# Feed-forward of the last layer: row scaling on ScalarE, two small operations per scale, twelve steps written out

**Trace summary.** One profiled execution on the slowest core, in us unless ns is written; L12 is line 12 of the kernel. 1 busy time (PEld: TensorE's weight loads), 2 busy tenths in 40 slices (PEclk: granted clock), 3 DMA queues, 4 the chain that ended last, 5 costly groups with the idle time before them and its releaser, 6 DMA issues. The chain is left out here.

```text
span 1713.4 us, 32785 instructions
## 1 busy us (share of the span) xinstructions
PE 1466.5 (86%) x11594; PEld 1282.4 (75%) x11594; DVE 975.7 (57%) x2436; ACT 635.9 (37%) x1409; POOL 417.5 (24%) x651
## 2 busy tenths in 40 slices
PE   5789998399987999999997299999999968984665
PEld 3466665389976788888886299999999957863554
DVE  4576663311214676666665655555555537866996
ACT  1233333021113544445442144444444413334553
POOL 2011101133304434434332110000010036730222
PEclk8699999699998999999999599999999989996888
DMA  7646330585410000000000445144436322100000
GB/s 150 111 82 118 64 51 14 201 286 167 135 40 25 8 8 20 20 14 20 8 1 19 157 170 174 46 153 171 168 105 245 105 80 68 51 6 1 13 12 25
DMA packets 99470, 141.93 MB, mean 83 GB/s; under 512 B 10208, under 2 KB 83424, under 8 KB 99232
## 3 DMA queue, kind: packets, MB, share of 16 engines
q1 hardware_dynamic: 81968, 111.92, 22.4%
q0 software_dynamic: 6368, 18.62, 3.8%
q10 hardware_dynamic: 11024, 9.97, 1.9%
HBM read 113.22 MB, written 14.42 MB: 74 GB/s over the span
## 5 line engine op out<-in xcount | busy, mean ns | idle before, releaser
L1795 PE MATMUL f_ph<-f_xgT,f_w 128*128 128x128 f32 x2496 | 287.5, 276 | 1.4 <-ACT f_xgT L1829 1.4
L1795 PEld LDWEIGHTS f_ph<-f_xgT,f_w 128*128 128x128 f32 x2496 | 284.2, 193 | 2.4 <-issue 1.3
L987 ACT ACTIVATE a_work<-a_ps,a_bias 128x128 f32<-128x128 f32 (+1 forms) x256 | 104.1, 419 | 172.1 <-issue 87.0
L1876 DVE TENSOR_TENSOR f_w_low<-f_w,f_w_high 128x2048 fp32r<-128x2048 f32 x39 | 89.4, 2292 | 103.7 <-ACT f_w_high L1835 103.7
L1187 POOL TENSOR_TENSOR a_work<-a_work,a_recip 128x256 f32<-128x256 f32 (+1 forms) x128 | 103.2, 827 | 147.0 <-DVE a_recip L1106 145.9
L1770 POOL DMA_INDIRECT f_xg<-normed_x,order x39 | 37.0, 950 | 350.2 <-PE f_px L1784 338.2
L574 DVE CUSTOM_DVE_ANT_0 a_shut_s<-a_ps,a_neg 128x256 f32<-128x256 f32 x256 | 93.0, 419 | 43.9 <-PE a_ps L253 43.5
L486 ACT ACTIVATE a_pT<-a_ps 128x1024 f32<-128x1024 f32 x64 | 65.5, 1024 | 122.2 <-PE a_ps L253 122.2
L1835 ACT ACTIVATE f_w_high<-f_w 128x2048 fp32r<-128x2048 f32 x39 | 74.5, 1910 | 85.3 <-DVE f_yg L1888 85.3
L1111 DVE TENSOR_TENSOR a_qk<-a_ps,a_qk 128x512 fp32r<-128x512 f32 x64 | 44.3, 691 | 96.6 <-ACT a_qk L1004 96.6
L1603 PEld LDWEIGHTS f_ph<-f_xgT,f_w 128*128 128x128 f32 x736 | 87.1, 195 | 6.7 <-issue 3.6
(11 more groups left out here) (335 smaller groups left out, 3466.3 us busy)
## 6 DMA issues: line engine op xcount, KB each, us to landing
f_w<-in_f_w SPq DMA_DIRECT2D x70, 1024.0 KB, 7.5
sorted_y<-f_yg ACTq DMA_DIRECT2D x62, 128.0 KB, 1.7
a_qs<-a_part SPq DMA_DIRECT2D x48, 128.0 KB, 4.3
a_ks<-a_part SPq DMA_DIRECT2D x42, 128.0 KB, 6.2
normed_x<-a_xn SPq DMA_DIRECT2D x16, 256.0 KB, 2.1
x<-in_x SPq DMA_DIRECT2D x8, 256.0 KB, 6.5
a_mask<-in_mask SPq DMA_DIRECT2D x8, 256.0 KB, 6.4
a_maskT<-in_maskT SPq DMA_DIRECT2D x8, 256.0 KB, 6.5
```

Source lines behind the costliest of these rows:

```text
L987: act.activation(prob[:, s, i, t * P:(P if t == 0 else TRI)], ps[:, SB + 2 * s + i, t * S:(t * S + P * (t + 1))], ACT.Exp, bias=bias[:, s, ...
L1795: mm = pe.matmul(ph[:, q, n, f * P:(f + 1) * P], w[:, s, k, (q * FQ + f) * P:(q * FQ + f + 1) * P], xgT[:, s, k, :], start=(k == 0), stop= ...
L1876: dve.tensor_tensor(w2_parts[1][:, s, :, :], w2[:, s, :, :], w2_parts[0][:, s, :, :], ALU.subtract).then_inc(w2_low, 1)
```

**Timings so far.**

| what | us |
|---|---|
| median of 3 runs (1707.17 to 1718.41) | 1709.68 |
| the profiled execution | 1715.31 |
| its span in the profile | 1713.4 |
| TensorE busy in the span | 1466.5 |
| VectorE busy | 975.7 |
| ScalarE busy | 635.9 |
| GpSimd busy | 417.5 |
| from the feed-forward's first operation (1552.51) to the end of its last residual (1708.99) | 156.5 |

**Task.**

```python
def act_quant(x):
    scale = 127.0 / jnp.clip(jnp.max(jnp.abs(x), axis=-1, keepdims=True), 1e-05)
    return jnp.clip(jnp.round(x * scale), -128, 127) / scale

def bit_linear(x, w):
    xq = x + jax.lax.stop_gradient(act_quant(x) - x)
    wq = w + jax.lax.stop_gradient(weight_quant(w) - w)
    return jnp.einsum('bsd,hd->bsh', xq, wq)
...
h = bit_linear(x, w1)
h = depthwise_conv1d(h.transpose(0, 2, 1), conv_w, conv_b)
h = h.transpose(0, 2, 1)
h = jax.nn.silu(h)
return bit_linear(h, w2)
...
x = x + _L3_ffn_ref(_layernorm(x, axis=-1), L3_ffn_w1, L3_ffn_conv_w, L3_ffn_conv_b, L3_ffn_w2)
```

**Patch.**

1. The scaling of a turned tile (128x1024, out of PSUM) that VectorE did is now an activation on ScalarE (`scaled`).
2. A scale takes two operations after its maximum (a clamp with a division by 127, and a reciprocal) where it took four; the last product of the tile's scale, `sqr`, is made by GpSimd, ahead of its rounding of the tile.
3. All twelve steps are written out; there is no hardware loop, and waits compare with constants. The stores to the output are written out too.
4. Within a step the parts have other places. A batch's second SiLU, and the scaling, rounding and so on of its second tile, stand in the next step.

The diff is cut to its core. Left out are lines in which only `pair` and `upto(pair, ...)` give way to plain numbers.

```diff
-        amax, amaxc, rec, qs, qr = (sb(n, [P, TB]) for n in ("amax", "amaxc", "rec", "qs", "qr"))
+        amax, qs, qr = (sb(n, [P, TB]) for n in ("amax", "qs", "qr"))
...
-        sax, saxc, srec, sqs, sqr = (sb(n, [P, TB]) for n in ("sax", "saxc", "srec", "sqs", "sqr"))
+        sax, sunit, sqs, sqr = (sb(n, [P, TB]) for n in ("sax", "sunit", "sqs", "sqr"))
...
-        def every_step(engine, step):
-
-            for n in range(4):
-                step(0, n)
-            with engine.Fori(0, (B - 4) // 2) as pair:
-                step(pair, 4)
-                step(pair, 5)
-            for n in range(B, B + 4):
-                step(0, n)
 
...
-        def upto(pair, i, of=1):
-
-            return pair * (2 * of) + (i + 1)
-
         @block.sync
         def _(sp):
-            with sp.Fori(0, B) as b:
-                sp.wait_ge(resid_done, 2 * b + 2)
-                sp.dma_start(out[bass.ds(b, 1)].rearrange("b (t p) d -> p (b t) d", p=P), x[:, bass.ds(b * TB, TB), :]
-                             ).then_inc(stored, 16)
+            for b in range(B):
+                sp.wait_ge(resid_done, TB * (b + 1))
+                sp.dma_start(out[b].rearrange("(t p) d -> p t d", p=P), x[:, b * TB:(b + 1) * TB, :]).then_inc(stored, 16)
             sp.wait_ge(stored, 16 * B)
 
...
-            def token_scale(pair, b, k):
+            def token_scale(b, k):
 
                 if k == 0:
-                    dve.wait_ge(xn_done, upto(pair, 2 * b + 1, 2))
+                    dve.wait_ge(xn_done, 2 * b + 2)
                     ins = dve.tensor_reduce(amax[:, :], xn[:, :, :], AX.X, ALU.max, apply_absolute_value=True)
                 else:
-                    dve.wait_ge(prep, upto(pair, 5 * b + k - 1, 5))
+                    dve.wait_ge(prep, 3 * b + k)
                 if k == 1:
-                    ins = dve.tensor_scalar(amaxc[:, :], amax[:, :], 1e-5, None, ALU.max)
+                    ins = dve.tensor_scalar(qr[:, :], amax[:, :], 1e-5, 1.0 / 127.0, ALU.max, ALU.mult)
                 if k == 2:
-                    ins = dve.reciprocal(rec[:, :], amaxc[:, :])
-                if k == 3:
-                    ins = dve.tensor_scalar(qs[:, :], rec[:, :], 127.0, None, ALU.mult)
-                if k == 4:
-                    ins = dve.tensor_scalar(qr[:, :], amaxc[:, :], 1.0 / 127.0, None, ALU.mult)
+                    ins = dve.reciprocal(qs[:, :], qr[:, :])
                 ins.then_inc(prep, 1)
 
...
-            def tile_scale(pair, b, t, k):
+            def tile_scale(b, t, k):
 
                 i = TB * b + t
                 c = slice(t, t + 1)
                 if k == 0:
-                    dve.wait_ge(s_turned, upto(pair, i, TB))
+                    dve.wait_ge(s_turned, i + 1)
                     dve.tensor_reduce(sax[:, c], pn[:, :], AX.X, ALU.max, apply_absolute_value=True
                                       ).then_inc(red_done, 1)
                     return
-                dve.wait_ge(red_done, upto(pair, 5 * i + k - 1, 5 * TB))
+                dve.wait_ge(red_done, 3 * i + k)
                 if k == 1:
-                    dve.tensor_scalar(saxc[:, c], sax[:, c], 1e-5, None, ALU.max).then_inc(red_done, 1)
+                    if i >= TB:
+                        dve.wait_ge(sqr_done, i - TB + 1)
+                    dve.tensor_scalar(sunit[:, c], sax[:, c], 1e-5, 1.0 / 127.0, ALU.max, ALU.mult).then_inc(red_done, 1)
                 if k == 2:
-                    dve.reciprocal(srec[:, c], saxc[:, c]).then_inc(red_done, 1)
-                if k == 3:
-                    dve.tensor_scalar(sqs[:, c], srec[:, c], 127.0, None, ALU.mult).then_inc(red_done, 1)
-                if k == 4:
                     if i >= TB:
-                        dve.wait_ge(resid_done, upto(pair, i - TB, TB))
-                    dve.tensor_scalar(sqr[:, c], saxc[:, c], 1.0 / 127.0, unit[:, 1:2], ALU.mult, ALU.mult
-                                      ).then_inc(red_done, 1)
-                if k == 5:
-                    if i >= TB:
-                        dve.wait_ge(sq_done, upto(pair, i - TB, TB))
-                    dve.tensor_scalar(s1[:, t, :], pn[:, :], sqs[:, c], MAGIC, ALU.mult, ALU.add).then_inc(s1_done, 1)
-
...
+                    dve.reciprocal(sqs[:, c], sunit[:, c]).then_inc(red_done, 1)
+
+            def residual(b, t):
+                xs = x[:, b * TB + t, :]
+                dve.wait_ge(o_ready, TB * b + t + 1)
+                dve.wait_ge(sqr_done, TB * b + t + 1)
                 dve.scalar_tensor_tensor(out=xs, in0=po[:, 0:D], scalar=sqr[:, t:t + 1], in1=xs,
                                          op0=ALU.mult, op1=ALU.add).then_inc(resid_done, 1)
 
-            def step(pair, n):
+            def step(n):
 
                 new, turn, hid, end, last = (is_batch(n - i) for i in range(5))
-                for place in range(2 * FT + 2):
-                    if turn and place < TB:
-                        unrounded(pair, n - 1, place)
-                    if end and 3 <= place < 9:
-                        tile_scale(pair, n - 3, 0, place - 3)
-                    if hid and place < 2 * FT:
-                        (first_tap, last_tap)[place % 2](pair, n - 2, place // 2)
-                    if end and place >= 12:
-                        tile_scale(pair, n - 3, 1, place - 12)
-                    if last and place in (3, 8):
-                        residual(pair, n - 4, (3, 8).index(place))
+                for place in range(2 * FT):
+                    if last and place < 3:
+                        tile_scale(n - 4, 1, place)
+                    if turn and place in (3, 4):
+                        unrounded(n - 1, place - 3)
                     if new and place in (5, 6):
-                        norm(pair, n, place - 5)
-                    if turn and place == 7:
-                        low_part(pair, n - 1)
-                    if new and place in (9, 10, 12, 14, 16):
-                        token_scale(pair, n, (9, 10, 12, 14, 16).index(place))
-
-            every_step(dve, step)
+                        norm(n, place - 5)
+                    if last and place in (6, 15):
+                        residual(n - 4, (6, 15).index(place))
+                    if new and place in (7, 9, 11):
+                        token_scale(n, (7, 9, 11).index(place))
+                    if end and 8 <= place < 11:
+                        tile_scale(n - 3, 0, place - 8)
+                    if turn and place == 12:
+                        low_part(n - 1)
+                    if hid:
+                        (first_tap, last_tap)[place % 2](n - 2, place // 2)
+
+            for n in range(B + 4):
+                step(n)
 
         @block.scalar
...
-            def turned_back(pair, b, t):
+            def scaled(b, t):
                 i = TB * b + t
-                act.wait_ge(q_turned, upto(pair, i, TB))
+                act.wait_ge(red_done, 3 * i + 3)
                 if i >= TB:
-                    act.wait_ge(o_ready, upto(pair, i - TB, TB))
+                    act.wait_ge(sq_done, i - TB + 1)
+                act.activation(s1[:, t, :], pn[:, :], ACT.Identity, bias=magic[:, 0:1], scale=sqs[:, t:t + 1]
+                               ).then_inc(s1_done, 1)
+
+            def turned_back(b, t):
+                i = TB * b + t
+                act.wait_ge(q_turned, i + 1)
+                if i >= TB:
+                    act.wait_ge(o_ready, i - TB + 1)
                 act.activation(sqT[:, t, :, :], pb[:, :, :], ACT.Copy).then_inc(sqT_out, 1)
 
-            def step(pair, n):
+            def step(n):
                 new, turn, hid, end, last = (is_batch(n - i) for i in range(5))
                 for f in range(FT):
-                    if last and f == 3:
-                        turned_back(pair, n - 4, 1)
                     if hid:
-                        middle_tap(pair, n - 2, f)
-                    if turn and f == 3:
-                        high_part(pair, n - 1)
-                    if hid and f % 4 == 3:
-                        silu(pair, n - 2, f // 4)
-                    if end and f == 7:
-                        turned_back(pair, n - 3, 0)
-                if new:
-                    rounded(pair, n)
-
-            every_step(act, step)
+                        middle_tap(n - 2, f)
+                    if last and f == 0:
+                        turned_back(n - 4, 0)
+                    if end and f == 1:
+                        silu(n - 3, 1)
+                    if last and f == 2:
+                        scaled(n - 4, 1)
+                    if hid and f == 4:
+                        silu(n - 2, 0)
+                    if end and f == 5:
+                        scaled(n - 3, 0)
+                    if turn and f == 5:
+                        high_part(n - 1)
+                    if new and f == 6:
+                        rounded(n)
+                    if last and f == 6:
+                        turned_back(n - 4, 1)
+
```

(179 more changed lines are left out.)

**Forecast.** The prediction took VectorE to set the feed-forward's pace, busy 16.1 of 17.1 us per step. Gains of 10.4 + 5.4 + 1 less 2 made 14.8 us, so 1709.7 became 1695 us, range 1683 to 1705.

**Effect.** The kernel now needs 1.2% more time.

The changed kernel takes 1732.51 us (median of 4 runs, 1730.48 to 1737.11); the kernel before took 1714.01 us beside it (1707.17 to 1718.41). The ratio is 1.0117, with a 95% interval of 1.0087 to 1.0147: slower by 1.2%.

A forecast was written before the change was run, and what follows sets the result against it.

The forecast's parts named there:

- Relief of VectorE: Feed-forward step: two scalings (2.6 us) and six small operations (0.6) leave VectorE, 3.2 us off 16.1, leaving 12.9.
- ScalarE's load: Feed-forward step: two passes over 128x1024, near 1.06 us each, raise ScalarE's busy time from 9.4 to 11.5 us.
- The wait per step: Full feed-forward step: VectorE waits about 1.6 us, so the step takes 14.5 us, 2.6 less than 17.1.
- the strongest way to no gain: Each step: chained copy, product, turn, hidden tile and last taps eat the whole 2.6 us; longer drain gives about 1712.
- Full steps: Four full feed-forward steps, each 2.6 us shorter, give 10.4 us.
- The steps around them: Three feed-forward steps that scale but are not full give about 1.8 us each, 5.4 in all.
- filling: Start of the feed-forward: shorter chains of small operations gain 1 us.
- Drain: End of the feed-forward: last batch's tiles queue behind the earlier batch's second tile, a copy and a product, costing 2 us.

**Why the prediction was wrong.**

**The outcome.** I forecast 1695 us, a gain of 14.8; it became 1732.5, a loss of 18.5 against the 1714.0 measured beside it. Faster by over 1% and within 1% had 0.96 of the chances together, slower 0.04, and the time lies above the range.

**The main cause.** The change put ScalarE's copy of the turned second tile last in its part of the step, behind the new scaling and the rounding of two tiles, and put TensorE's product (which needs the copy), its turn of the next tile and its eighth hidden tile in a row behind it. Both engines work in order. So in each full step TensorE waited 5.4 us for a copy whose input had been ready for 6.0, and VectorE, the busiest engine, waited 5.86 us for the eighth tile. With that one call moved ahead of the scaling, all else unchanged, the kernel took 1705.7 us, 0.57% less than before the change (interval 0.41% to 0.73%), and a full step took 16.1 us instead of 20.4 (mean of three in the profile of its slowest execution).

**Relief of VectorE: right but for one operation.** I took 3.2 us from its 16.1 per step and expected 12.9 us. It was busy for 13.7 us, of which 1.2 were the extra length of one normalisation that took 1.6 us instead of 0.4 beside GpSimd; without that, 12.5.

**ScalarE's load: right.** Expected 11.5 us, measured 11.8. The scaling took 1.20 us each, where I had taken a SiLU's 1.06.

**The wait per step: the step that failed.** I saw the chain of copy, product, turn, hidden tile and taps, and named its full form as the strongest way to no gain, but priced all of VectorE's waiting at 1.6 us per step, with no sum behind that number. VectorE was idle for 6.8 us of a 20.4 us step, 5.86 of them in this one wait. What I had left out is, first, the length of ScalarE's queue ahead of the copy: scaling 1.20, high part 0.59, tap 0.57 and two roundings 1.09, then the copy's 1.02, which overlap to 4.0 us from the scaling's start to the copy's end (1615.20 to 1619.23). Second, that VectorE has nothing left to work off meanwhile: it was done 5.86 us before the eighth tile's tap could start. Even my adverse case, in which the chain only eats the gain (1712 us), was too mild: a full step had been 17.1 us and became 20.4.

**TensorE's clock: a term that was missing.** Behind the hole the product took 1.89 us instead of 1.05, and the turn 1.92 instead of 1.04, at a granted clock of 0.83 over the step: part of it ran at 1.2 GHz, the rest at 2.4. With the hole filled by 38 products that nobody reads, the clock was 1.00 and the step 18.3 us, 2.1 less, and the kernel took 1720.3 us. The Trainium skill, in "TensorE: Matmul & The Clock Gate", under "What's actually happening", says that the engine's default is throttled to 1.2 GHz and that activity releases it to 2.4. By that rule such a hole is paid twice, and these runs agree: 2.1 us of the step went away though the wait for the copy stayed.

Slow work as such wasn't new. The kernel before had a slow turn and a slow product in each full step too, behind a hole of 0.9 to 1.0 us; in one of them:

```profile
1626.75 1.95 PE L2747 MATMUL f_pn<-ident,f_sT 128*128 128x128 f32 x8 [0.91 <-DVE f_s L2602]
1628.49 1.88 PE L2765 MATMUL f_po<-t_w2q,f_sqT 128*128 128x256 bf16 x8
```

There VectorE had work of its own meanwhile, and waited only 1.1 us in the whole step. In the changed kernel VectorE waits for that work.

**The old places would not have given the gain either.** With all parts put back where they stood, but the new arithmetic kept, the kernel took 1726.1 us; with ScalarE's first scaling one place earlier there, 1714.5 us, the same as before within its interval. So 3.6 us less work per step for VectorE brought nothing in that order: it waited 3.2 us per step for rounded rows, where it had waited 1.1 before. The premise that VectorE's busy time sets the step held only for the kernel before. Whether another place for the scaling would gain there wasn't tried.

**The sum by stretches.** Full steps: 10.4 us less expected, 11.3 more measured (three took 20.4 us, the fourth 18.7). The steps around them: 5.4 less expected; the two behind the full ones took 4.4 more, and all up to the first residual took 1.6 less, where filling was to give 1 and the step before the full ones 1.8. Drain: 2 more expected, 6.2 more measured (19.8 against 13.6 us); its sign was right and its size three times too small. The last batch's two tiles have their maxima taken 6.8 us apart, 5.3 before, since the turn of the second stands behind a product that waits for a copy behind the first one's scaling. Not all of this need be the change's: with the loop and the stores written out and nothing else changed, one profile shows 1.8 us more in the two steps behind the full ones and 1.4 us more in the drain.

**The loop: rightly left out.** Written out alone, it changed a full step by nothing (17.1 us) and the time by 0.17% (-0.06% to +0.39%).

With the copy early and the hole filled, a full step took 15.4 us. That is 0.9 above the 14.5 that I had forecast. With the late copy and the hole behind it out of the way, the kernel took 1702.3 us, 0.55% (9.3 us) under the kernel before, not the 14.8 us of the forecast. Its profile says where the rest went: the four full steps took 9.1 us less than before, the two behind them 2.5 less and the filling 1.2 less, but the drain 4.3 us more (17.9 against 13.6), where I had put 2.

**What to carry to other kernels.**

When work moves from the busiest engine to another, the step's new length is not read off from busy times; walk each in-order queue from the moment that an input is ready to the moment that its consumer starts, and add up what stands between. Put what another engine waits for ahead of what only fills a buffer for the next step: one call moved that way was worth some 27 us here (1732.5 to 1705.7). And when a hole opens on TensorE in a chain that others wait for, allow for slower work behind it too: 2.1 us per step here, behind a hole of 5.4.

**What I had not expected of the hardware.**

With the copy early, a hole of only 1.72 us ahead of the product was followed in one step by work at the lower clock (product 1.86 us, turn 1.91), and 14 products in it, 1.70 us long, kept the clock at 1.00 over the whole step. But the same hole of 1.72 us was followed by a product at full speed (1.05 us) in two other steps of that profile. In the kernel before, a hole of 1.75 us ahead of a turn (at 1619.46) was followed by a turn at full speed (1.09 us), and one of 0.91 us by a slow one (1.95 us). So the length of the one hole doesn't tell.

The profile with the loop written out shows how much single executions differ outside the full steps. The full steps are those of the kernel before, but the rest of its feed-forward took 4.7 us longer: 1.5 us in the filling, at a granted clock of 0.56 where the kernel before had 0.70; 1.8 us in the two steps behind the full ones, at 0.80 and 0.82 for 1.00 and 0.88; and 1.4 us in the drain, at nearly the same clock (0.73 and 0.74). Its timed runs don't tell it from the kernel before.

VectorE's normalisation of 128x256 (fp32, in SBUF, one tensor and two column scalars) takes 0.40 us alone. Beside GpSimd's rounding of 128x1024 it took 1.63 and 1.99 us and ended 0.15 us behind it. In the changed kernel:

```profile
1629.37 0.40 DVE L2519 TENSOR_SCALAR f_xn<-x,f_mean,f_rstd 128x256 f32<-128x256 f32 x1
1629.69 0.47 DVE L2555 SCALAR_TENSOR_TENSOR f_y<-f_ph,t_cwu,f_y 128x256 f32<-128x256 f32 x1
1630.09 1.63 DVE L2519 TENSOR_SCALAR f_xn<-x,f_mean,f_rstd 128x256 f32<-128x256 f32 x1
```

GpSimd's operation ran from 1629.67 to 1631.56 there. The tap between the two, which reads one tensor from PSUM and one from SBUF, kept its 0.47 us beside it. The Trainium skill says in "GPSIMD Engine Reference", under "Specifications", that GpSimd shares its SBUF interfaces with VectorE and contends with instructions in a 2-port mode or with two SBUF inputs, and in "VectorE: DVE Perf Modes" the table under "The perf-mode tier table (the rule you actually need)" puts an fp32 `tensor_scalar` in SBUF in a double-rate mode. The trace agrees, and adds the price: in these steps the operation ended only once GpSimd was done, and took 1.2 to 1.6 us longer than alone. It was so before the change too, at 0.7 us per step: the operation that takes the rounding's scale out of the rows again took 1.05 us at 1627.76 beside GpSimd and 0.34 us at 1629.13 alone.
